# Expert weights folded into the adapters: two experts in column tiles of 64, with seven half-size products in place of eight

## The edit

The output of a unit (two experts, 512 columns) is split in two halves of adapters (four each) and two halves of columns (256 each), and the 1,024 rows of W that are summed over in two halves. The 64 columns of A for four adapters fill half of TensorE's columns, so two experts sit side by side in column tiles of 64. In the first two of the eight units the eight products of halves are done plainly. In the other six they are seven products (Strassen's scheme in Winograd's form): sums S1 to S4 of A are made once, and VectorE makes four sums T1 to T4 of the quarters of W in each unit, in place. P1 + P6 and then + P5 accumulate in one PSUM bank, P7 + P4 in another; ScalarE copies what is between (P1, U2, P7, U4), and VectorE adds the four quarters of the result into the staging tile C. From there four DMAs per unit move the rows inside SBUF into M; the copies by VectorE and ScalarE, the swapped A and the slot table of the routing are gone. The host lays W out by quarters, so that a 1 MB load has 8 KB in a row per partition (2 KB before). The loads of x, two at a time, come later, one unit ahead of their use, and there are seven W buffers.

```diff
+    products = []
+    for u in range(UNITS):
+        if not fast(u):
+            products += [(u, q) for q in range(4)]
+        else:
+            products += [(u, "P1")] + ([(u - 1, "P4")] if fast(u - 1) else [])
+            products += [(u, "P3"), (u, "P2"), (u, "P6"), (u, "P7"), (u, "P5")]
+    products.append((LAST, "P4"))
...
+    released = []
+    for u in range(UNITS):
+        released += [(u, q) for q in ((R22, R12, R11, R21) if fast(u) else (R11, R12, R22, R21))]
...
-        def rows_in_step(engine, copy, rows, quadrants, s):
-            if s % 2:
-                if s >= 3:
-                    rows_left(engine, copy, rows, quadrants, (s - 3) // 2)
-                rows_after_even(engine, copy, rows, quadrants, (s - 1) // 2)
-            elif s >= 2:
-                rows_after_odd(engine, copy, rows, quadrants, (s - 2) // 2)
...
+        def move_rows(engine, u):
+
+            blk, i = u // SLOTS, u % SLOTS
+            engine.wait_ge(part_made, (u + 1) * PARTS)
+            for a in range(FOUR):
+                engine.dma_start(M_sb[Q * i:Q * i + Q, blk * NA + a:(blk + 1) * NA:FOUR, :], C_sb[u % 2][a:P:FOUR, :, :]
+                                 ).then_inc(rows_moved[u % 2], DMA)
...
+            load_W(1, R21)
+            for u in range(2, UNITS):
+                load_W(u, R11)
+                if BxT_duo(u - 1) is not None:
+                    for d in range(DUO):
+                        load_x(BxT_duo(u - 1) + d)
+                for q in (R12, R22, R21):
+                    load_W(u, q)
...
+            for u in range(FIRST_FAST, UNITS):
+                if sums_duo(u) is not None:
+                    for d in range(DUO):
+                        copy_BxT(sums_duo(u) + d)
+                copy_chain(u, "P1")
+                move_rows(act, u - 1)
+                copy_chain(u, "U2")
+                if g_duo(u) is not None:
+                    for d in range(DUO):
+                        copy_GT(g_duo(u) + d)
+                store_final(u - 1, "end")
+                copy_chain(u, "P7")
+                copy_chain(u, "U4")
+                if sums_duo(u) is not None:
+                    exps(sums_duo(u))
+                store_final(u, "mid")
...
+            def subtract(out, a, b):
+                nc.vector.tensor_tensor(out, a, b, ALU.subtract).then_inc(W_sums, 1)
+
+            def sum_T1(u):
+
+                W_here(u, R12)
+                dve.wait_ge(product_done, done_at[u, "P1"])
+                subtract(W_of(u, R11), W_of(u, R12), W_of(u, R11))
+
+            def sum_T3(u):
+
+                W_here(u, R22)
+                dve.wait_ge(W_sums, sums_at(u, "T1"))
+                subtract(W_of(u, R12), W_of(u, R22), W_of(u, R12))
+
+            def sum_T2(u):
+
+                dve.wait_ge(product_done, done_at[u, "P3"])
+                dve.wait_ge(W_sums, sums_at(u, "T3"))
+                subtract(W_of(u, R22), W_of(u, R22), W_of(u, R11))
+
+            def sum_T4(u):
+
+                dve.wait_ge(product_done, done_at[u, "P2"])
+                dve.wait_ge(W_sums, sums_at(u, "T2"))
+                subtract(W_of(u, R21), W_of(u, R21), W_of(u, R22))
...
+            for u in range(FIRST_FAST, UNITS):
+                if fast(u - 1):
+                    parts_C22_C12(u - 1)
+                sum_T1(u)
+                if fast(u - 1):
+                    part_C21(u - 1)
+                add_window(u - 1, "end")
+                sum_T3(u)
+                sum_T2(u)
+                part_C11(u)
+                sum_T4(u)
+                add_window(u, "mid")
+                if sums_duo(u) is not None:
+                    route(sums_duo(u))
+            parts_C22_C12(LAST)
+            part_C21(LAST)
...
+            def tile_product(acc, lhs, u, q, k, e, start, stop, goes_on=False):
+                return nc.tensor.matmul(acc[e * T:(e + 1) * T, 0:N], lhs.rearrange("p r a -> p (r a)"),
+                                        W_sb[buffer_of[u, q]][:, k, e, :], start=start, stop=stop, skip_group_check=goes_on,
+                                        tile_position=(0, e * T))
...
+            def product(u, name, acc, lhs, q, start=True):
+                for k in range(HALF):
+                    for e in range(PAIR):
+                        part = tile_product(acc, lhs(k), u, q, k, e, start and k == 0, k == HALF - 1, not start)
+                        if k == HALF - 1:
+                            made[0] += 1
+                            part.then_inc(product_done, 1)
+                assert made[0] == done_at[u, name]
...
+            def product_P6(u):
+                pe.wait_ge(W_sums, sums_at(u, "T2"))
+                pe.wait_ge(chain_copied, chain_at(u, "P1"))
+                product(u, "P6", ps_X, lambda k: S2[:, k], R22, start=False)
...
+            for u in range(FIRST_FAST, UNITS):
+                product_P1(u)
+                if fast(u - 1):
+                    product_P4(u - 1)
+                product_P3(u)
+                product_P2(u)
+                if sums_duo(u) is not None:
+                    for d in range(DUO):
+                        sums_and_logits(sums_duo(u) + d)
+                if g_duo(u) is not None:
+                    for d in range(DUO):
+                        g_transposes(g_duo(u) + d)
+                window(u, "mid")
+                product_P6(u)
+                product_P7(u)
+                product_P5(u)
+                if BxT_duo(u) is not None:
+                    for d in range(DUO):
+                        BxT_product(BxT_duo(u) + d)
+                window(u, "end")
+            product_P4(LAST)
             for f in OUTSIDE:
                 final(f)
```

More of the change, by code:

```diff
@@ L18 @@
 DUO = 2
-ROUTE_OPS = 20
-GAP_OP = 8
+ROUTE_OPS = 19
+GAP_OP = 7
 WARM_UP = 6
-W_BUFFERS = 6
-X_LAG = 3
 A_FIRST = 2
-FINAL_FROM = 10
-FINALS_INSIDE = 5
+W_BUFFERS = 7
+PLAIN_UNITS = 2
+CHAIN = 4
+SUMS = 4
+PARTS = 4
+ROW_MOVES = 4
 def adaln_ffn(nc, x, ids, A, B, gate_w, W, out):
     NB, _, CS = x.shape
-    E, H, O = W.shape
-    NA = E
-    K = H // P
+    NA = E = NB
+    K = gate_w.shape[1] // Q
     HALF = K // 2
+    QUARTERS, _, KEN = W.shape
+    PAIR = 2
+    N = KEN // (HALF * PAIR)
+    UNITS = QUARTERS // 4
+    SLOTS = E // PAIR
+    BLOCKS = UNITS // SLOTS
+    NW = 2 * N
+    O = BLOCKS * NW
     C = O // P
@@ new lines, in adaln_ffn, with fast @@
+    R11, R12, R22, R21 = range(4)
+    def fast(u):
+        return u >= FIRST_FAST
+    products = []
[6 more added lines that the diff above has]
+    products.append((LAST, "P4"))
+    done_at, count = {}, 0
+    for u, name in products:
+        count += PAIR if fast(u) else 2 * PAIR
+        done_at[u, name] = count
@@ new lines, in adaln_ffn @@
+    released = []
+    for u in range(UNITS):
+        released += [(u, q) for q in ((R22, R12, R11, R21) if fast(u) else (R11, R12, R22, R21))]
+    buffer_of, landed_at, had_before, uses = {}, {}, {}, [0] * W_BUFFERS
+    for n, (u, q) in enumerate((u, q) for u in range(UNITS) for q in range(4)):
+        had_before[u, q] = released[n - W_BUFFERS] if n >= W_BUFFERS else None
+        buffer_of[u, q] = n if n < W_BUFFERS else buffer_of[had_before[u, q]]
+        uses[buffer_of[u, q]] += 1
+        landed_at[u, q] = uses[buffer_of[u, q]] * DMA
@@ L56, in adaln_ffn, with chain_at, sums_at, part_at @@
+    last_reader = {R11: "P5", R12: "P7", R22: "P6", R21: "P4"}
+    def chain_at(u, name):
+        return (u - FIRST_FAST) * CHAIN + {"P1": 1, "U2": 2, "P7": 3, "U4": 4}[name]
+    def sums_at(u, name):
+        return (u - FIRST_FAST) * SUMS + {"T1": 1, "T3": 2, "T2": 3, "T4": 4}[name]
+    def part_at(u, name):
+        order = ("C11", "C22", "C12", "C21") if fast(u) else ("C12", "C22", "C11", "C21")
+        return u * PARTS + order.index(name) + 1
     finals = [(b, 0) for b in range(NB)] + [(b, 1) for b in range(NB)]
-    INSIDE = FINALS_INSIDE
+    window_final = {(5, "mid"): 0, (5, "end"): 1, (6, "mid"): 2, (6, "end"): 3, (7, "mid"): 4}
@@ L58, in adaln_ffn, with duo, BxT_duo, sums_duo @@
+    INSIDE = len(window_final)
     OUTSIDE = list(range(INSIDE, 2 * NB))
+    def duo(d):
+        return d * DUO if 0 <= d < NB // DUO else None
+    def BxT_duo(u):
+        return duo(u - FIRST_FAST)
+    def sums_duo(u):
+        return duo(u - FIRST_FAST - 1)
+    def g_duo(u):
+        return duo(u - FIRST_FAST - 2)
     with ExitStack() as ctx:
@@ L68, in sem @@
             return ctx.enter_context(nc.semaphore(name))
[L70 to L72 removed]
+        ids_sb = sb("ids_sb", [1, NB], I32)
         ident = sb("ident", [P, P])
         count_up = sb("count_up", [P, R])
[L75 removed]
         own = sb("own", [P, NA])
[L77 removed]
         fold = sb("fold", [P, QUADS, Q])
         ranks = sb("ranks", [P, Q])
[L81 removed]
+        A_T = sb("A_T", [P, K, 2, R, FOUR])
+        S1, S2, S3, S4 = (sb(f"S{n}", [P, HALF, R, FOUR]) for n in range(1, 5))
         B_sb = sb("B_sb", [P, NA, C * R])
@@ L108, in adaln_ffn @@
         GT = sb("GT", [P, NB, S])
```

(228 more changed lines are left out.)

192 lines of the change are left out of this document (90 added, 102 removed).

## What the kernel has to compute

```python
Bx  = einsum('bni,bri->bnr', x, B[ids])          # x: 8 x 256 x 1024, rank 16, 8 adapters
y   = einsum('bnr,bor->bno', Bx, A[ids])         # LoRA product, 1024 wide
lg  = einsum('bsh,he->bse', y, gate_w)           # 8 experts
val, idx = top_k(lg, 2); probs = softmax(val)
w_e = einsum('bsk,bske->bse', probs, one_hot(idx, 8))
out = x + einsum('bseo,bse->bso', einsum('bsh,eho->bseo', y, W), w_e)   # W: 8 x 1024 x 1024
```

## Baseline

| what | before |
| --- | --- |
| median of 3 runs | 167.09 us (166.68 to 167.42) |
| the profiled execution | 166.64 us, span 164.9 us |
| TensorE busy | 156.5 us (95%) |
| VectorE busy | 81.6 us (50%) |
| ScalarE busy | 45.6 us (28%) |
| granted TensorE clock over the span | 1.00 of full speed |
| read from HBM, written | 43.13 MB, 8.39 MB |
| chain of work that ended last | TensorE 90%, DMA 6% |

### Its profile

How to read it: one execution, slowest core, us unless ns; L and a number is a source line. 1 busy time by engine, 2 the same in 40 slices (tenths; PEclk the granted TensorE clock), 3 DMA queues, 4 the chain that set the end, 5 groups by cost and what they waited for, 6 DMA issues and landing times.

```text
span 164.9 us, 1744 instructions
## 1 busy us (share of the span) xinstructions
PE 156.5 (95%) x591; PEld 84.6 (51%) x591; DVE 81.6 (50%) x217; ACT 45.6 (28%) x87; POOL 15.0 (9%) x46
## 2 busy tenths in 40 slices
PE   6669999999999999999999999999999999999990
PEld 6224444434544454445454555564646464788870
DVE  2023015806590639262935198093608460699871
ACT  0400244206331434134611550152205220610000
POOL 4000001000200020002020001010101010123310
PEclk9999999999999999999999999999999999999999
DMA  5899999999999999999999999599970303019976
GB/s 134 307 399 391 389 414 381 411 383 410 386 406 386 410 387 405 393 401 400 393 388 388 383 384 320 101 344 351 336 287 0 127 0 127 0 46 405 401 316 231
DMA packets 21256, 51.62 MB, mean 313 GB/s; under 512 B 1152, under 2 KB 1408, under 8 KB 20224
## 3 DMA queue, kind: packets, MB, share of 16 engines
q1 hardware_dynamic: 19808, 47.98, 78.7%
q10 hardware_dynamic: 1440, 3.54, 6.0%
HBM read 43.13 MB, written 8.39 MB: 312 GB/s over the span
## 4 chain that ended last, share of the span: by engine, by line
PE 90%; DMA 6%; SPq 1%; DVE 0%; issue 0%
PE ps_P L489 66%; PE ps_F L538 8%; DMA W_sb<-W_dram 6%; PE ps_P L538 5%; PE ps_B L504 5%; PE ps_B L538 3%; PE ps_B L514 2%; PE ps_B L522 1%; SPq L241 1%; DVE x_keep L462 0%; PE ps_F L562 0%; PE ps_F L572 0%; PE ps_F L568 0%
## 5 line engine op out<-in xcount | busy, mean ns | idle before, releaser
L489 PE MATMUL ps_P<-W_sb,A_T 128*128 128x512 f32 x256 | 115.3, 599 | 2.6 <-DMA W_sb<-W_dram 2.6
L489 PEld LDWEIGHTS ps_P<-W_sb,A_T 128*128 128x128 f32 x256 | 47.4, 191 | 57.4 <-issue 52.5
L170 DVE COPY M_sb<-ps_P 32x512 f32<-32x512 f32 x32 | 21.8, 682 | 46.1 <-PE ps_P L489 45.7
L170 ACT COPY M_sb<-ps_P 32x512 f32<-32x512 f32 x32 | 18.5, 578 | 34.7 <-PE ps_P L489 34.4
L175 DVE COPY M_sb<-ps_P 16x512 f32<-16x512 f32 x32 | 21.8, 682 | 0.7
L175 ACT COPY M_sb<-ps_P 16x512 f32<-16x512 f32 x32 | 18.5, 578 | 4.9 <-DVE x_keep L462 4.3
L306 POOL COPY M_now<-M_sb 128x512 f32 x16 | 9.8, 614 | 70.2 <-PE ps_F L538 49.5
L538 PE MATMUL ps_F<-GT,M_now 128*128 128x256 f32 x64 | 15.1, 379 | 0.0
L538 PEld LDWEIGHTS ps_F<-GT,M_now 128*128 128x128 f32 x64 | 12.2, 190 | 3.8 <-issue 2.4
L462 DVE TENSOR_TENSOR x_keep<-x_keep,ps_F 128x512 f32<-128x512 f32 x16 | 10.4, 684 | 0.5 <-PE ps_F L538 0.4
L538 PE MATMUL ps_P<-GT,M_now 128*128 128x256 f32 x40 | 9.3, 382 | 0.0
(11 more groups left out here) (55 smaller groups left out, 45.2 us busy)
## 6 DMA issues: line engine op xcount, KB each, us to landing
W_sb<-W_dram SPq DMA_DIRECT2D x31, 1024.0 KB, 14.1
x_keep<-x_dram SPq DMA_DIRECT2D x8, 1024.0 KB, 16.1
out_dram<-x_keep SPq DMA_DIRECT2D x10, 512.0 KB, 2.9
out_dram<-x_keep ACTq DMA_DIRECT2D x5, 512.0 KB, 5.2
W_sb<-W_dram SPq DMA_DIRECT2D x2, 256.0 KB, 3.9
W_sb<-W_dram SPq DMA_DIRECT2D x1, 512.0 KB, 6.8
B_sb<-B_dram SPq DMA_DIRECT2D x1, 512.0 KB, 14.1
A_T<-A_dram ACTq DMA_DIRECT2D x1, 384.0 KB, 4.7
```

The lines of the kernel that those rows point to most:

```text
L170: return copy(M_sb[Q * i:Q * i + Q, blk * NA + 2 * j + odd_adapter, :], ps_P[n][Q * j:Q * j + Q, :])
L489: last = nc.tensor.matmul(ps_P[s % BANKS][:], A_T[s % 2][:, kk, :], W_sb[m % W_BUFFERS][:, k, :], start=(kk == 0), stop=(kk == K - 1))
```

## Expected

TensorE was taken to bound the kernel where the change acts. From 167.1 us: less 10.3 saved, plus 10.8 of waits for sums, plus 0.5 for row moves, less 0.3 at the start, gives 167.8 us; range 163.5 to 172.

## On the chip

The kernel now needs 10.2% more time.

The changed kernel took 184.84 us (median of 4 runs, 182.63 to 187.51) against 167.18 us for the kernel before beside it. The ratio is 1.1017, 95% interval 1.0911 to 1.1122: slower by a tenth. The profiled execution took 182.63 us, the shortest of the four; its span is 180.9 us, 16.0 more than before.

The account below looks back on a forecast made before the run.

Parts of the forecast that it names:

- The price of the saving: TensorE, six units with seven products: 12.0 us per unit in place of 13.7 plain, giving back 10.3 us.
- The sums: VectorE's T1 to T4 in six units: an estimated 2.28 us each, their order making TensorE wait 10.8 us in all.
- the term of the row moves: DMA queues: 3.7 MB ahead of the last weights, at about 395 GB/s, adding 0.5 us.
- its slower case: Supply on the DMA queues: 3.7 MB are 9.3 us; if half shows as waits for weights, 172 us.
- The end: After the last unit: three finals cover the last row moves, so nothing is added.

## Review

### Why the prediction was wrong

The forecast was 167.8 us, in a range of 163.5 to 172; measured were 184.84 us. The main cause is the row moves inside SBUF, which write into 32 neighbouring partitions. Sent to every fourth partition instead, in pieces of 4 KB in place of 2 KB, they leave the kernel at 174.6 us; sent straight across all 128 partitions, in pieces of 2 KB, at 173.6 us. The same moves put beside the untouched kernel before raise it from 166.9 to a median of 181.6 us (178.5 to 184.3). They account for 10 to 11 of the 17.0 us by which the forecast fell short. With the moves cut to 64 bytes the kernel still took 173.8 us, 6.0 above the forecast; what its trace shows there that had no term is a wait for GpSimd of 4.0 us and a lower clock after two waits (a product of 3.37 us in place of 1.95, a final of 3.51 in place of 1.89).

- **The price of the saving was right.** Seven products in place of eight were to give back 10.3 us, at 1.73 us for a half-size product. The trace after shows 1.73 us. No run kept the whole saving: with moves of 64 bytes and sums over half of the columns the kernel took 161.5 us, 5.4 us below the kernel before.
- **The sums were sized right, but did not set the pace.** 2.28 us were forecast for one sum, 2.30 measured; waits of 10.8 us in all were forecast. TensorE waited 3.5 us for them, because it came late for want of weights and the sums ran meanwhile. With moves of 64 bytes it waited 7.2 us: 3.8, 1.2, 0.8, 0, 0.2 and 1.1 us in the six units, where 3.8, 1.9, 1.3, 0, 1.3 and 2.5 had been forecast. Halving the sums there brought 173.8 down to 161.5 us. As an account of the kernel as it is the term fails: halving the sums alone brought 184.8 only to 181.1 us.
- **The step that failed is the term of the row moves.** The prediction priced 3.7 MB at the rate of the loads, 395 GB/s, and added 0.5 us; even its slower case, half of 9.3 us, ended at 172 us. A set of 0.52 MB took an estimated 4.1 us of all queues, not 1.3, so seven sets took 29 us of queues that had little to spare. It mattered that much because loads were already the second limit: 6.3 MB a unit are 15.2 us at 415 GB/s, under the 16.6 us that units 3 and 4 took with moves of 64 bytes, and 4.1 us more made a period of 19.2 us. The runs price it at 10.2 us (destination spread) to 11.0 us (moves of 64 bytes).
- **Where the time was lost.** TensorE waited 9.7 us for x and W in units 2 to 5, but not all of that was lost: without it, it waited longer for sums in unit 2 (3.8 us) and for GpSimd in unit 5 (4.0 us). The profile with moves of 64 bytes has a span 8.7 us shorter. Against it, units 3 and 4 took 5.4 us more together (18.9 and 19.6 us against 16.6 each), the stretch behind the last unit 2.6 us and the start 1.0 us; units 2, 5, 6 and 7 took the same within 0.2 us.
- **What makes them slow is the place of the destination.** The DMAs into 32 neighbouring partitions and those into every fourth one have the same source, number and size, and differ beside the place only in the piece, 2 KB against 4 KB; the second cost an estimated 1.7 us a set. The straight moves across 128 partitions rule out the piece alone: theirs are of 2 KB, and the kernel took 173.6 us. Whether neighbouring partitions are slow only together with the small piece or the source in steps of four was not tried. The Trainium skill, page "SBUF — State Buffer", section "Door 1: The DMA port swizzle", says that the bandwidth of a DMA depends on how many of the 16 SBUF ports its partitions reach, and that partitions 0 to 31 reach 8 of them. Its rule for the port, worked out for every fourth partition, gives all 16. The trace agrees in direction. By its 218 GB/s for 8 ports a set would be an estimated 2.4 us; the trace gave 4.1 us, beside loads that shared the queues. Why it is more than that estimate was not tried.
- **The end was not covered.** The prediction let three finals hide the last moves. They landed 4.4 us after the last was issued, itself 2.0 us after the last part of the result was done, and the fourth final waited 2.4 us for its rows. With every fourth partition as the destination it waited at most 0.3 us there. This is part of the 10.2 to 11.0 us.
- **A wait was left out.** The first final waited 2.9 us for GpSimd, which had to stage two more batches first, beside VectorE's sums, and then ran at the lower clock (TensorE's line first, then GpSimd's):

```profile
106.96 3.38 PE L728 MATMUL ps_F<-GT,M_now 128*128 128x256 f32 x8 [2.90 <-POOL M_now L349]
```

```profile
103.31 0.37 POOL L328 COPY B_now<-B_sb 128x128 f32 x1 [16.36 <-PE ps_L L699]
103.63 0.20 POOL L331 COPY sums_now<-sums 128x24 f32 x1
103.77 2.44 POOL L328 COPY B_now<-B_sb 128x128 f32 x1
106.16 0.20 POOL L331 COPY sums_now<-sums 128x24 f32 x1
106.30 1.16 POOL L349 COPY M_now<-M_sb 128x512 f32 x2
```

The same copy took 0.37 us and then 2.44 us; the second ran while VectorE made a sum (from 103.78 us, 2.28 us long). The Trainium skill, page "SBUF — State Buffer", section "Who interferes with whom", says that a VectorE instruction with two SBUF inputs and a GpSimd instruction that reads SBUF shut each other out for the length of the one that came first. The trace agrees in that the copy ended 0.15 us after the sum; their starts are 0.01 us apart, so which came first can't be read. Halving the sums cut the wait from 2.9 to 1.4 us, and with moves of 64 bytes from 4.0 to 1.4 us. No run took it away by itself.

### What to carry to other kernels

Price a DMA inside SBUF by the partitions that it writes, and by what it takes from the other traffic on the same queues, not by bytes at the rate of the loads. Where loads keep the queues full, a kernel has a second limit close under the first, and a change that relieves TensorE and adds to DMA has to be summed on both, unit by unit. If two new costs can hide each other, take each away alone and both together: here 11.0 and 3.7 us alone became 23.3 together.

### What the runs showed of the hardware

- Two 64-wide column tiles, loaded with the same weights and fed different moving data, run side by side at full pace: 32 records of 256 columns in 3.46 us, against 3.46 us for 16 records of full width.
- HBM loads with rows of 8 KB per partition ran at 406 to 426 GB/s in slices 1 to 4, before the first move; those of the kernel before, 2 KB a row, at 381 to 414 in slices 2 to 23.
- A set of 0.52 MB into 32 neighbouring partitions held the whole traffic at 281 to 327 GB/s for 10 us; the same bytes into every fourth partition, in pieces of 4 KB, at 360 to 399 for 6 us.
- TensorE's granted clock, 1.00 throughout before, fell to 0.50 (1.2 of 2.4 GHz) after TensorE had been busy for 1.06 us of two and then for 0.04 us of two; the final that followed took 3.38 us; one at full clock took 1.89. The columns are as in the stretches above, the clock third from the end:

```profile
103.00:105.00 2.00, 1.06 (x10) 0.82 (x9) 2.00 (x3) 0.00 (x0) 1.69 (x3) 1.00 1.11 303
105.00:107.00 2.00, 0.04 (x1) 0.04 (x1) 1.06 (x1) 0.00 (x0) 2.00 (x4) 0.85 0.99 284
107.00:109.00 2.00, 2.00 (x5) 1.64 (x6) 0.00 (x0) 0.00 (x0) 0.47 (x1) 0.50 1.03 289
```
